# A Swin block: the high half of FC1's result from a second activation, and whole image rows in transfers

## The diff under test

ScalarE runs the GELU twice on the same PSUM tile: once into the f32 tile, once into the f16 high half. VectorE's cast is gone. The bank of an FC1 tile is free after the second activation. The split of the subtractions stays at even tiles on VectorE and odd tiles on GpSimd, with semaphores by engine. A transfer moves whole rows of 56 pixels, and GpSimd rotates the columns as it copies into windows and back, each in three pieces. The list of banks and the orders of all engines are new.

```diff
-PAIR_MOVES, EDGE_MOVES = 16 * 8, 16 * 16
+PAIR_MOVES, EDGE_MOVES = 16 * 4, 16 * 8
-CUT = W - SHIFT
+FULL, LAST = W - WS, W - (WS - SHIFT)
...
+        ON_POOL = (1, 3, 5, 7, 9, 11)
+        def low_done(m, i):
+            there = i % (2 * HT) in ON_POOL
+            n = sum((j in ON_POOL) == there for j in range(i + 1))
+            return ((low_dve, low_pool)[there],
+                    (len(ON_POOL) if there else 2 * HT - len(ON_POOL)) * m + n)
...
             if kind == "f":
-                return [(gelu_done, 2 * HT, i + 1)]
+                return [(hh_done, 2 * HT, i + 1)]
...
-                            image = tensor[b + par, c0:c1, row * W:(row + rows) * W].rearrange(
-                                "c (r w) -> c r w", w=W)
-                            yield image[:, :, SHIFT:W], tile[:, r, 0:CUT]
-                            yield image[:, :, 0:SHIFT], tile[:, r, CUT:W]
+                            yield (tensor[b + par, c0:c1, row * W:(row + rows) * W],
+                                   tile[:, r, :].rearrange("c r w -> c (r w)"))
...
             def activate(m, i):
                 par, j = i // HT, i % HT
                 act.wait_ge(f1_full, 2 * HT * m + i + 1)
...
-                wait(act, (h_even, h_odd)[j % 2], HT * m + HT // 2 * (par - 1) + j // 2 + 1)
-                act.activation(gelu[:, j, :], bank("f", i)[:, 0:T], ACT.Gelu,
-                               bias=bias[:, BF1 + j:BF1 + j + 1], scale=1.0 / W_SCALE
-                               ).then_inc(gelu_done, 1)
+                if par == 1:
+                    act.wait_ge(*low_done(m, j))
+                else:
+                    wait(act, *low_done(m - 1, HT + j))
+                wait(act, f2_full, 3 * m)
+                for tile, done in ((gelu[:, j, :], gelu_done), (h_hi[par][:, j, :], hh_done)):
+                    act.activation(tile, bank("f", i)[:, 0:T], ACT.Gelu,
+                                   bias=bias[:, BF1 + j:BF1 + j + 1], scale=1.0 / W_SCALE
+                                   ).then_inc(done, 1)
...
-            def hidden_hi(m, i):
-                par, j = i // HT, i % HT
-                dve.wait_ge(gelu_done, 2 * HT * m + i + 1)
-                wait(dve, f2_full, 3 * m)
-                dve.tensor_copy(h_hi[par][:, j, :], gelu[:, j, :]).then_inc(hh_done, 1)
...
+            def pieces(wins, rows):
+                wins = wins[:, :].rearrange("p (w r c) -> p w r c", w=NW, c=WS)
+                yield (wins[:, 0:NW - 1], rows[:, :, SHIFT:SHIFT + FULL]
+                       .rearrange("p r (w c) -> p w r c", c=WS))
+                yield (wins[:, NW - 1:NW, :, 0:WS - SHIFT], rows[:, :, LAST:W].unsqueeze(1))
+                yield (wins[:, NW - 1:NW, :, WS - SHIFT:WS], rows[:, :, 0:SHIFT].unsqueeze(1))
...
-                pool.tensor_copy(xw[:, :].rearrange("p (w r c) -> p w r c", w=NW, c=WS),
-                                 xs[:, :, :].rearrange("p r (w c) -> p w r c", c=WS)
-                                 ).then_inc(xw_ready, 1)
+                for wins, cols in pieces(xw, xs):
+                    last = pool.tensor_copy(wins, cols)
+                last.then_inc(xw_ready, 1)
...
-                pool.tensor_tensor(dst[:, :, :].rearrange("p r (w c) -> p w r c", c=WS),
-                                   x1[:, :].rearrange("p (w r c) -> p w r c", w=NW, c=WS),
-                                   b_fc2_sb[:, part:part + 1].unsqueeze(2).unsqueeze(3)
-                                   .to_broadcast([128, NW, WS, WS]), ALU.add).then_inc(out_ready, 1)
+                for wins, cols in pieces(x1, dst):
+                    last = pool.tensor_tensor(cols, wins, b_fc2_sb[:, part:part + 1].unsqueeze(2)
+                                              .unsqueeze(3).to_broadcast(list(wins.shape)), ALU.add)
+                last.then_inc(out_ready, 1)
```

More of the change, by code:

```diff
@@ L591, in iteration @@
                 if has(m):
-                    turn_probs(m, 2)
+                    scores(m, 5)
                 if has(r):
-                    hidden(r, 6)
-                    hidden(r, 7)
+                    hidden(r, 1)
+                if has(m):
+                    turn_probs(m, 0)
                 if has(u):
-                    queries_keys(u, 1)
+                    to_channels_1(u, 1)
+                if has(m):
+                    turn_probs(m, 1)
+                if has(r):
+                    hidden(r, 2)
+                    hidden(r, 3)
                 if has(m):
@@ L600, in iteration @@
                     attend(m, 1)
-                    attend(m, 2)
+                    turn_probs(m, 2)
+                if has(u):
+                    to_channels_1(u, 2)
+                if has(m):
                     turn_probs(m, 3)
                 if has(u):
-                    queries_keys(u, 2)
+                    queries_keys(u, 0)
+                if has(r):
+                    to_channels_2(r, 2)
+                    hidden(r, 4)
+                if has(m):
+                    attend(m, 2)
+                    attend(m, 3)
@@ new lines, in iteration @@
+                if has(u):
+                    queries_keys(u, 1)
+                if has(r):
+                    hidden(r, 5)
+                    hidden(r, 6)
+                if has(u):
+                    values(u, 0)
+                    queries_keys(u, 2)
+                    scores(u, 0)
+                    scores(u, 1)
+                if has(m):
+                    turn_probs(m, 4)
+                if has(r):
+                    hidden(r, 7)
+                if has(m):
+                    turn_probs(m, 5)
+                    turn_probs(m, 6)
+                    project_a(m, 0)
@@ L605, in iteration @@
+                if has(u):
+                    queries_keys(u, 3)
+                if has(m):
+                    turn_probs(m, 7)
+                    attend(m, 4)
+                    attend(m, 5)
+                if has(u):
+                    values(u, 1)
                 if has(r):
                     hidden(r, 8)
-                if has(u):
-                    queries_keys(u, 3)
+                if has(t):
+                    to_tokens_1(t, 0, slot)
                 if has(r):
                     hidden(r, 9)
-                if has(u):
-                    values(u, 0)
@@ L641, in iteration @@
                     project_a(m, 1)
[L642 to L646, removed]
                     project_b(m)
                 if has(u):
-                    queries_keys_45(u, 1)
+                    queries_keys_45(u, 0)
+                    values(u, 2)
                 if has(m):
@@ L652, in iteration @@
                     to_tokens_2(m, 1, slot)
-                if has(u):
-                    values(u, 2)
+                if has(r):
+                    hidden(r, 10)
+                    hidden(r, 11)
                 if has(m):
                     to_tokens_2(m, 2, slot)
+                if has(u):
+                    values(u, 3)
+                if has(m):
                     to_tokens_2(m, 3, slot)
+                if has(t):
+                    to_tokens_1(t, 2, slot)
+                    to_tokens_1(t, 3, slot)
+                if has(u):
+                    queries_keys_45(u, 1)
                 if has(r):
                     contract_a(r, 1)
[L660 to L665, removed]
                 if has(u):
@@ L669, in iteration @@
                 if has(m):
+                    to_channels_2(m, 0)
                     to_channels_2(m, 1)
-                    to_channels_2(m, 2)
-                if has(u):
-                    values(u, 3)
+                if has(r):
+                    contract_b(r)
+                if has(m):
+                    hidden(m, 0)
                 if has(t):
                     to_channels_1(t, 0)
[L676 to L680, removed]
                 if has(u):
                     scores(u, 4)
[L683 to L697, removed]
             for t in range(0, PAIRS + 3):
@@ L873, in iteration @@
                     activate(r, 9)
+                if has(m):
+                    attended_hi(m, 1)
                 if has(u):
-                    queries_keys_hi(u, 3)
+                    values_hi(u, 1)
+                    queries_keys_45_hi(u, 0)
+                if has(t):
+                    normalise_1(t, 0)
+                    normalise_1(t, 1)
+                if has(u):
+                    values_hi(u, 2)
                 if has(r):
                     activate(r, 10)
+                    activate(r, 11)
                 if has(u):
-                    values_hi(u, 0)
-                if has(m):
-                    probs_hi(m, 4)
-                    probs_hi(m, 5)
-                    attended_hi(m, 0)
-                if has(r):
-                    activate(r, 11)
-                if has(m):
-                    probs_hi(m, 6)
-                    probs_hi(m, 7)
-                    load_table(m, 1)
-                if has(u):
-                    values_hi(u, 1)
```

(258 more changed lines are left out.)

106 lines of the change are left out of this document (8 added, 98 removed), and 22 rows, old and new, of the table ORDER.

## What the kernel has to compute

```python
shortcut = x
xn = _ln(x, norm1_g, norm1_b)
xs = jnp.roll(xn, (-SHIFT, -SHIFT), axis=(1, 2))
xw = windows(xs)                      # 7x7 pixels each
q, k, v = split(xw @ qkv_w.T + qkv_b)
attn = softmax(q * SCALE @ k.T + rpb + mask)
out = (attn @ v) @ proj_w.T + proj_b
x = shortcut + jnp.roll(unwindows(out), (SHIFT, SHIFT), axis=(1, 2))
h = _ln(x, norm2_g, norm2_b)
h = jax.nn.gelu(h @ fc1_w.T + fc1_b, approximate=False)
x = x + h @ fc2_w.T + fc2_b
```

## Where the time went without the edit

| | before |
|---|---|
| time, median of 3 runs | 3201.57 us (3196.55 to 3202.66) |
| the profiled execution: its time / its span | 3226.94 us / 3225.1 us |
| busy share of the span: TensorE, VectorE, ScalarE, GpSimd | 92%, 84%, 68%, 58% |
| DMA packets, of them under 512 bytes | 711397, 709488 |
| DMA bytes | 88.55 MB |
| chain that ended last | PE 42%, DVE 33%, issue 12%, ACT 7%, POOL 4% |

### One profiled run, no edit

The page is one execution under the profiler, slowest core; times in us unless marked ns, Lnnn a source line. Parts: engine busy times, 40 slices in busy tenths (PEclk is TensorE's granted clock), DMA queues, the critical chain, the costliest instruction groups (busy, mean ns, idle before and its releaser), DMA issues.

```text
span 3225.1 us, 139592 instructions
## 1 busy us (share of the span) xinstructions
PE 2961.1 (92%) x56368; PEld 2056.0 (64%) x56368; DVE 2716.9 (84%) x7078; ACT 2207.5 (68%) x4478; POOL 1880.4 (58%) x2764
## 2 busy tenths in 40 slices
PE   4899999999999999999999999999999999999997
PEld 3666666666666666666666666666666666666664
DVE  5788888888888888888888888888888888888885
ACT  2676676676676776776766766766766767667763
POOL 3465665565565565565655655655655656566554
PEclk8899999999999999999999999999999999999998
DMA  3043342342331442342432333423324423322101
GB/s 62 10 33 25 25 33 24 27 32 20 31 33 18 33 33 18 33 29 22 33 27 24 33 24 26 33 22 29 33 20 30 30 21 33 27 24 33 25 11 24
DMA packets 711397, 88.55 MB, mean 27 GB/s; under 512 B 709488, under 2 KB 710320, under 8 KB 710768
## 3 DMA queue, kind: packets, MB, share of 16 engines
q1 hardware_dynamic: 708016, 78.95, 30.0%
q10 hardware_dynamic: 2752, 0.67, 0.1%
HBM read 41.01 MB, written 38.54 MB: 25 GB/s over the span
## 4 chain that ended last, share of the span: by engine, by line
PE 42%; DVE 33%; issue 12%; ACT 7%; POOL 4%; another core or an unknown queue 1%; ACTq 1%; DVEq 0%; DMA 0%; POOLq 0%
PE ps L355 22%; PE ps L572 6%; DVE h_lo L1117 5%; DVE h_hi L1112 4%; DVE stats L986 4%; DVE row_max L1088 3%; PE ps L404 3%; PE ps L473 3%; DVE logits L1081 2%; PE ps L527 2%; PE ps L504 2%; DVE v_lo L1073 2%; POOL rstd L1288 2%; ACT x L797 2%; PE ps L419 2%
## 5 line engine op out<-in xcount | busy, mean ns | idle before, releaser
L1351 POOL TENSOR_TENSOR logits<-logits,row_max 128x392 f32<-128x392 f32 x384 | 354.3, 936 | 319.7 <-DVE row_max L1088 300.8
L808 ACT ACTIVATE gelu<-ps,bias 128x392 f32<-128x392 f32 x768 | 430.2, 590 | 116.4 <-PE ps L355 112.3
L1359 POOL TENSOR_TENSOR probs<-expd,row_inv 128x392 f32<-128x392 f32 x384 | 332.4, 866 | 302.3 <-DVE row_inv L1098 289.7
L730 ACT ACTIVATE xn_tok<-ps,shift,rstd 98x192 f32<-98x192 f32 x512 | 234.1, 511 | 340.0 <-POOL shift L1291 338.4
L1345 POOL TENSOR_TENSOR h_lo<-gelu,h_hi 128x392 f16<-128x392 f32 x384 | 385.3, 1009 | 51.0 <-DVE h_hi L1112 48.3
L1284 POOL TENSOR_TENSOR var<-mv,eps_sb 98x4 f32<-98x4 f32 x256 | 51.7, 202 | 607.1 <-DVE mv L994 603.0
L1112 DVE CAST h_hi<-gelu 128x392 f16<-128x392 f32 x768 | 340.0, 456 | 3.8 <-ACT gelu L808 3.6
L986 DVE BATCH_NORM_STATS2 stats<-ps 98x6 f32<-98x192 f32 x1024 | 305.9, 353 | 7.6 <-PE ps L405 2.3
L1117 DVE TENSOR_TENSOR h_lo<-gelu,h_hi 128x392 f16<-128x392 f32 x384 | 310.3, 821 | 0.1
L1288 POOL TENSOR_TENSOR rstd<-var,power_sb 98x4 f32<-98x4 f32 x256 | 258.8, 1011 | 20.0
L1081 DVE SCALAR_TENSOR_TENSOR logits<-ps,score_bias 128x392 f32<-128x392 f32 x384 | 209.7, 561 | 67.3 <-PE ps L473 35.8
(11 more groups left out here) (168 smaller groups left out, 9949.9 us busy)
## 6 DMA issues: line engine op xcount, KB each, us to landing
xa<-in_x SPq DMA_DIRECT2D x112, 185.5 KB
out_dram<-out_a SPq DMA_DIRECT2D x112, 185.5 KB
xb<-in_x SPq DMA_DIRECT2D x112, 92.8 KB
out_dram<-out_b SPq DMA_DIRECT2D x112, 92.8 KB
xa<-in_x SPq DMA_DIRECT2D x112, 10.5 KB
xb<-in_x SPq DMA_DIRECT2D x112, 5.2 KB
out_dram<-out_a SPq DMA_DIRECT2D x112, 10.5 KB
out_dram<-out_b SPq DMA_DIRECT2D x112, 5.2 KB
```

Source lines behind the costliest of these rows:

```text
L808: act.activation(gelu[:, j, :], bank("f", i)[:, 0:T], ACT.Gelu, bias=bias[:, BF1 + j:BF1 + j + 1], scale=1.0 / W_SCALE).then_inc(gelu_done, 1)
L1351: pool.tensor_tensor(rows, rows, row_max[:, n, :].unsqueeze(2) .to_broadcast([128, NW, N]), ALU.subtract).then_inc(s_shifted, 1)
L1359: pool.tensor_tensor(probs[:, par, p].rearrange("p g b n -> p (g b) n")[:, :, 0:N], expd[:, n % PH, :].rearrange("p (w n) -> p w n", n=N), ...
```

## Expected

TensorE has the most work, 45.3 of 48.2 us per pair of image bands, and VectorE's order keeps it idle 2.9 us. Regaining 1.6 us over 64 pairs, 102 us off 3201.57, gives about 3100 us, between 3030 and 3190.

## Measured

The kernel now needs 4.0% less time.

The kernel after takes 3073.16 us (median of 4 runs, 3067.91 to 3075.84), the kernel before 3200.72 us beside it: a ratio of 0.9601, 95% interval 0.9584 to 0.9618, some 127 us less.

A forecast was written before the change was run, and what follows sets the result against it.

The forecast's parts named there:

- VectorE's order held TensorE up: Middle of the kernel: waits through VectorE's cast, subtraction and k_lo leave TensorE 2.9 us idle per pair of image bands.
- the relief would give 1.6 us a pair, 102 us: Taking twelve casts, 5.4 us a pair, off VectorE returns half to two thirds of TensorE's idle 2.9 us, over 64 pairs.
- Whole rows make the transfers cheaper, but they don't bound: the DMA share is 0.34: Image transfers: moving whole rows is cheaper but was given no share of the forecast gain.
- TensorE's busy time, which the forecast held fixed: Mid-kernel TensorE work, 45.3 us a pair; gaining more than 2.9 us a pair would need its own records to shrink.
- ScalarE would have room: Twelve more activations, 7.1 us a pair, raise ScalarE from 34.3 to about 41.4 us, still under TensorE.
- the way to the other side: In-order ScalarE holds FC1's banks and everybody waits: 0.7 us more a pair, about 3245 us; slower given 0.16.
- splitting GpSimd's copies and sums in three would cost some 2.4 us a pair: Twelve small extra pieces at about 0.2 us each bring GpSimd from 28.9 to some 31.3 us a pair, under the period.

## Review

### Why the prediction was right about the time and wrong about a step

The forecast was 3100 us, the measured time is 3073.16 us, inside the range. The total came out near because one step was too large and another, left at nothing, was not nothing; that the two misses nearly cancel is luck.

Main cause: TensorE, the engine with the most work, stands less, for two reasons. Its waits for VectorE fell from 114.3 to 45.1 us over the span. Its stops without a visible semaphore ("issue" in the profile), the long ones of them waits for the next block of instructions, fell from 71.8 to 33.4 us, and its busy time from 2961.1 to 2907.6 us, at a mean granted clock of 0.989 instead of 0.983. The runs bear both out: the kernel after with only its image rows cut into small packets again took 1.0013 of the time of before, instead of 0.9601; the kernel after with twelve idle casts a pair put on VectorE took 0.9806. These losses add up to more than the whole gain, so no fixed share of it belongs to either reason.

- That VectorE's order held TensorE up was right. With the cast left out of the kernel before and nothing in its place, the time fell to 0.9870 and TensorE's waits for VectorE from 114.3 to 54.0 us.
- That the relief would give 1.6 us a pair, 102 us, was too much. The new kernel with the old transfers took 0.9804 of the time of before, some 63 us, about 1 us a pair. VectorE's busy time fell by 3.5 us a pair, not by 5.4: its records overlap one another (the durations of its single records sum to 3186.4 us before and 2847.8 us after, against busy times of 2716.9 and 2495.1 us), so the mean of one cast times twelve counts too much. For the same reason ScalarE's busy time rose by 4.7 us a pair and not by the 7.1 us of twelve activations. While the small packets are there, TensorE's stops at "issue" also stay (68.7 us in the new kernel with the old transfers).
- The step that failed is "Whole rows make the transfers cheaper, but they don't bound: the DMA share is 0.34". Whole rows alone, in the kernel before, brought 39 us (0.9885). The share says how long the DMA engines work, not who is held up by it. With small packets TensorE stopped for up to 3.8 us at a time without a visible semaphore and then ran at the lower clock (a mean of 0.76 in a 14 us window around one stop). TensorE's busy time, which the forecast held fixed, shrank too: whole rows alone brought it from 2961.1 to 2912.4 us. The signs were in the profile before: 711397 packets, nearly all under 512 bytes, and 71.8 us in which TensorE stood at "issue", 36.9 us of it in 18 stops of up to 3.6 us at one line.
- That ScalarE would have room was right for the new orders and wrong for the old: the second activation alone, in the old orders, took 3312.22 us, 116 us more than before, with TensorE waiting 100.7 us for ScalarE instead of 31.5 us. This is the way to the other side that the prediction named, at 3245 us; it happens, and the new orders and banks are what avoids it (3131.77 us with the same transfers).
- That splitting GpSimd's copies and sums in three would cost some 2.4 us a pair was right in size: these operations took 265.0 us over the span before and 428.0 us after, 2.5 us a pair more, with small pieces of 204 to 391 ns and shorter large ones (841 to 759 ns, 536 to 495 ns). GpSimd's busy time rose by only 79 us, as other operations of it became shorter (the subtractions from 1009 to 928 ns). It stays off the chain (4% before, 1% after).

What the stops at "issue" are is shown for the long ones. The engines' instructions come through DMA as well: the page before has 461 packets on an instruction queue, 7.55 MB, 16 KB each, and TensorE's 118057 instructions make 461 blocks of 256. All 18 of its stops of 1 us or more in the kernel before lie at the same place of such a block and end 1.3 to 1.6 us after a packet of that queue. With the rows cut into small packets in the kernel after, the stops at this place rose from 29.8 to 80.3 us. The Trainium skill says on its page "Runtime: NRT & Kernel Launch", under "Instruction fetch mechanics", that each engine's sequencer fetches its instructions by a DMA queue of its own in blocks of 16 KiB and that crossing a block's boundary is "mostly hidden". The size agrees with the 16 KB a packet; the hiding does not hold at these stops, and here the measurement decides.

What is not settled: the shorter stops at "issue" are not traced to anything, and neither are 9 of the 39 stops of 1 us or more with the rows cut in place. The orders and banks by themselves, with the cast kept in tuned places, were not measured. Why rows cut in place cost more (1.0013) than the old transfers that land rotated (0.9804, on another chip) is open; the same number of packets took 26.0% of the DMA engines' time there and 21.1% here, and TensorE's stops at "issue" were 115.3 and 68.7 us.

### What to carry to other kernels

Add up what the bounding engine waits for by releaser, "issue" among it, before judging a transfer by the DMA share: small packets can hold up engines that never wait for their data. Where such stops recur at the same place in every 256 instructions of an engine, as all 18 long ones did here, its instructions come late. Work moved from one engine to another needs its order and its buffers moved with it; here the same move was 3.7% slower in the old orders and part of a 4.0% gain in the new. The parts of a change need not add up: here putting back the packets alone cost all of the gain, and putting back VectorE's load alone cost half of it.

### What the hardware showed that was not expected

The same 78.9 MB in 708016 packets instead of 65968 took an otherwise unchanged kernel from 0.9601 to 1.0013 of the time of the kernel before, with the DMA engines at 26.0% instead of 9.0%: far from full on average, but crowded in bursts (in a window of 70 us they were 90% busy or more for some 9 us and under 10% for most of the rest). TensorE's long stops lay at a fixed place in every block of 256 of its instructions. A TensorE stop of 3.07 us in the kernel before was followed by some 5 us in which a 128x392 product took 0.53 us instead of 0.33 us.
